# First attention: transposes of the probabilities placed between matrix products

## The edit

`pT`, `project` and `q` become generators that yield after each matmul, and `in_turn` draws from two of them alternately: transpose, product, transpose, product, until the six transposes are used up, and then the remaining six products alone. The first pair's transposes alternate with the products of `project`, the second pair's with those of `q`. The waits at the head of `project` and `q` now come after the first transpose of the pair, and the wait for the odd head's probabilities now comes after three products. The set of matmuls and every other engine's program are the same.

```diff
--- before.py
+++ after.py
@@ -13,6 +13,7 @@
 
 
 
+import itertools
 from contextlib import ExitStack
 
 import concourse.bass as bass
@@ -668,7 +669,14 @@
                                 i = pe.matmul(prep_bank[:, pr * SEQ:(pr + 1) * SEQ], w[:, k, cols], c[:, par, k, :],
                                               start=(n == 0), stop=(n == 3 * KD - 1))
                                 n += 1
-                    i.then_inc(q_mm, 1)
+                                if n == 3 * KD and pr == 1:
+                                    i.then_inc(q_mm, 1)
+                                yield
+
+                def in_turn(transposes, products):
+
+                    for _ in itertools.zip_longest(transposes, products):
+                        pass
 
                 def scores(b0, p):
                     u = b0 * QB + p
@@ -697,7 +705,9 @@
                         r = slot(p, pr, h)
                         for n, c in enumerate((0, P, 2 * P)):
                             i = pe.transpose(pT_bank[h][:, n * P:(n + 1) * P], probs[:, r, c:c + P], ident[:, :])
-                        i.then_inc(pT_mm, 1)
+                            if n == 2:
+                                i.then_inc(pT_mm, 1)
+                            yield
 
                 def values(b0, p):
                     u = b0 * QB + p
@@ -728,7 +738,9 @@
                                 i = pe.matmul(wo_bank[:, t * D:(t + 1) * D], o[:, pr, t * P:(t + 1) * P], w[:, 2 * j + pr, :],
                                               start=(j == 0 and n == 0), stop=(j == QB - 1), skip_group_check=True)
                                 n += 1
-                    i.then_inc(wo_mm, 1)
+                                if n == 12:
+                                    i.then_inc(wo_mm, 1)
+                                yield
 
                 def step(b0, r):
                     nb, npar, ok = ahead(b0, r, 1)
@@ -744,16 +756,10 @@
                         kv(nb)
                     if ok and r % QB == 3:
                         v(nb)
-                    if there(b0, r):
-                        pT(b0, r, 0)
-                    if there(b0, r - 1):
-                        if isinstance(b0, int) and b0 * QB + r - 1 == 0:
-                            pe.wait_ge(wo_low, 1)
-                        project(b0, r - 1)
-                    if there(b0, r):
-                        pT(b0, r, 1)
-                    if there(b0, r + 2):
-                        q(b0, r + 2)
+                    if there(b0, r - 1) and isinstance(b0, int) and b0 * QB + r - 1 == 0:
+                        pe.wait_ge(wo_low, 1)
+                    in_turn(pT(b0, r, 0) if there(b0, r) else (), project(b0, r - 1) if there(b0, r - 1) else ())
+                    in_turn(pT(b0, r, 1) if there(b0, r) else (), q(b0, r + 2) if there(b0, r + 2) else ())
                     if there(b0, r):
                         values(b0, r)
```

## The computation

```python
def _L0_xattn_ref(Q, K, V, W_q, W_k, W_v, W_o):
    q = (Q @ W_q).reshape(B, Sq, NUM_HEADS, D_K).transpose(0, 2, 1, 3)
    k = K @ W_k
    v = V @ W_v
    scores = jnp.einsum('bhqd,bkd->bhqk', q, k) / jnp.sqrt(jnp.float32(D_K))
    causal = jnp.tril(jnp.ones((Sq, Sk), dtype=bool))
    scores = jnp.where(causal[None, None], scores, NEG_INF)
    attn = jax.nn.softmax(scores, axis=-1)
    out = jnp.einsum('bhqk,bkd->bhqd', attn, v)
    out = out.transpose(0, 2, 1, 3).reshape(B, Sq, NUM_HEADS * D_V)
    return out @ W_o
...
x = x + jnp.tanh(g_xattn[0]) * _L0_xattn_ref(_layernorm(x, axis=-1), ctx_1024, ctx_1024, ...)
```

## Baseline

| what | value |
|---|---|
| median of 3 runs | 984.67 us (984.03 to 985.9) |
| the profiled execution's own time | 982.83 us |
| its span | 981.0 us |
| PE busy with matmuls | 878.5 us (90%) |
| PE weight loads busy | 726.3 us (74%) |
| ACT busy | 683.5 us (70%) |
| DVE busy | 626.2 us (64%) |
| POOL busy | 525.1 us (54%) |
| stretch from 200 to 400 us: PE busy | 200.00 of 200 us, granted clock 1.00 |
| same stretch: ACT, DVE, POOL busy | 157.19, 129.14, 103.03 us |

### Its profile

The page is one execution under the profiler, slowest core; times in us unless marked ns, Lnnn a source line. Parts: engine busy times, 40 slices in busy tenths (PEclk is TensorE's granted clock), DMA queues, the critical chain, the costliest instruction groups (busy, mean ns, idle before and its releaser), DMA issues. The chain is left out here.

```text
span 981.0 us, 24067 instructions
## 1 busy us (share of the span) xinstructions
PE 878.5 (90%) x7058; PEld 726.3 (74%) x7074; DVE 626.2 (64%) x2222; ACT 683.5 (70%) x1880; POOL 525.1 (54%) x992
## 2 busy tenths in 40 slices
PE   4899999999999999999995999979999776777775
PEld 4798889999888999889984455559999763444443
DVE  2566566666666666666665455356666756898894
ACT  3787777877787777877775555545555325999996
POOL 2655535555455544555444222745444834888885
PEclk9999999999999999999998899989999887999998
DMA  8100000000000000400000000001101000000001
GB/s 218 46 23 23 0 21 21 21 12 9 21 21 21 0 21 21 136 14 0 1 2 22 1 1 0 1 22 34 32 32 32 1 1 1 23 22 32 30 23 44
DMA packets 26537, 24.76 MB, mean 25 GB/s; under 512 B 5248, under 2 KB 25856, under 8 KB 26496
## 3 DMA queue, kind: packets, MB, share of 16 engines
q1 hardware_dynamic: 26208, 24.26, 8.1%
q10 hardware_dynamic: 288, 0.00, 0.0%
HBM read 20.06 MB, written 4.19 MB: 25 GB/s over the span
## 5 line engine op out<-in xcount | busy, mean ns | idle before, releaser
L383 POOL TENSOR_SCALAR probs<-probs,rowinv 128x128 f32<-128x128 f32 x256 | 96.0, 375 | 162.5 <-DVE rowinv L553 161.1
L458 ACT ACTIVATE probs<-probs,negmax 128x256 f32<-128x256 f32 x256 | 127.6, 498 | 0.0
L384 POOL TENSOR_SCALAR probs<-probs,rowinv 128x256 f32<-128x256 f32 x256 | 123.4, 482 | 0.0
L699 PE MATMUL bank<-ident,probs 128*128 128x128 f32 x768 | 107.1, 275 | 0.8 <-POOL probs L384 0.8
L547 DVE CUSTOM_DVE_ANT_0 probs<-bank,mask 128x256 f32<-128x256 f32 x256 | 107.4, 420 | 0.0
L686 PE MATMUL bank<-k_sb,q_sb 64*128 64x256 f32 (+1 forms) x1024 | 103.7, 343 | 3.0 <-ACT q_sb L449 2.3
L553 DVE RECIPROCAL rowinv<-rowsum 128x4 f32<-128x4 f32 x128 | 22.5, 175 | 128.8 <-ACT probs L458 128.8
L456 ACT ACTIVATE probs<-probs,negmax 128x128 f32<-128x128 f32 x256 | 100.5, 392 | 2.1 <-DVE negmax L547 2.1
L686 PEld LDWEIGHTS bank<-k_sb,q_sb 64*128 64x128 f32 x1024 | 87.5, 191 | 18.0 <-issue 11.6
L713 PE MATMUL bank<-probsT,v_sb 128*64 128x256 f32 (+1 forms) x1024 | 97.3, 332 | 1.3 <-DVE probsT L557 1.3
L545 DVE CUSTOM_DVE_ANT_0 probs<-bank,mask 128x128 f32<-128x128 f32 x256 | 73.3, 286 | 27.8 <-PE bank L686 26.7
(11 more groups left out here) (230 smaller groups left out, 2578.0 us busy)
## 6 DMA issues: line engine op xcount, KB each, us to landing
x_all<-in_x_dram SPq DMA_DIRECT2D x16, 256.0 KB, 2.8
ctx_sb<-in_ctx_dram SPq DMA_DIRECT2D x16, 256.0 KB, 2.9
ctx<-in_ctx_dram SPq DMA_DIRECT2D x16, 256.0 KB, 2.6
out_dram<-x_all SPq DMA_DIRECT2D x16, 256.0 KB, 2.1
raw<-in_L_xattn_W_q_dram SPq DMA_DIRECT2D x1, 1024.0 KB, 7.4
raw<-in_L_xattn_W_o_dram SPq DMA_DIRECT2D x1, 1024.0 KB, 10.1
raw<-in_L_ffn_w_gate_dram SPq DMA_DIRECT2D x1, 1024.0 KB, 7.6
raw<-in_L_ffn_w_up_dram SPq DMA_DIRECT2D x1, 1024.0 KB, 10.4
```

What stands on the lines that cost most here:

```text
L383: pool.tensor_scalar(probs[:, r, 0:P], probs[:, r, 0:P], rowinv[:, r, 0:1], 1.0, ALU.mult, ALU.mult)
L384: pool.tensor_scalar(probs[:, r, P:BLK], probs[:, r, P:BLK], rowinv[:, r, 1:2], 1.0, ALU.mult, ALU.mult).then_inc(norm_done, 1)
L458: act.activation(probs[:, r, P:BLK], probs[:, r, P:BLK], ACT.Exp, bias=negmax[:, r, 1:2], scale=-1.0, accum_out=rowsum[:, r, 1:2]).then_in ...
L699: i = pe.transpose(pT_bank[h][:, n * P:(n + 1) * P], probs[:, r, c:c + P], ident[:, :])
```

## On the chip

The kernel now needs 0.63% more time.

The changed kernel took 991.19 us (990.0 to 991.65, 4 runs) against 984.65 us before (984.03 to 985.9, 4 runs): ratio 1.0063, 95% interval 1.0046 to 1.008. It is slower, by 0.6%. A second timing of the same two kernels, made with the experiments, gave 985.89 us against 982.19 us, ratio 1.0044 (1.0025 to 1.0062). Ratios are taken between the means of the runs, so they can differ a little from the quotient of the medians.

The account below looks back on a forecast made before the run. The prediction took PE to be the bound in the first attention. It summed 984.7 us + 1 to 2.5 for slots + 2 for waits to about 988 us, range 978 to 1000 us.

Parts of the forecast that it names:

- alternating saves no slots and costs about 0.04 us a step: First attention, PE: switches replace ten transpose-to-transpose slots in each of 64 steps, adding 2 to 3 us in all.
- The strongest way to the other side: PE product slots: twelve a step shrink by 0.01 us, saving 8 us, ending at 977 us; chance of faster 0.24.
- ACT's first copy come 0.7 us later: First attention: the first pair's transposes end 0.7 us later, at 1.55 us after their start, delaying ACT's copies and `oH`.
- all but 0.05 us of the slack gone: ACT's second copy would end near 315.58 with the values wanting it at 315.63; the 0.75 us slack is gone.
- the projection want oL 0.6 us sooner: `project` wants `oL` 0.6 us sooner while `oH` is delayed too; about 0.1 us left there.
- the waits at 0 to 0.1 us a step: First attention, PE: exposed waits of 0 to 6 us in all, likeliest 0.03 us a step, 2 us.

## Review

### Why the prediction was right, and where it was not

The change is slower by 6.5 us in the first timing and 3.7 us in the second (ratios 1.0063 and 1.0044); the forecast was 988 us, 3.3 us slower. The main cause is that alternating puts the first product of each group, with the wait at its head, behind one transpose instead of six. That brings it 0.55 us forward, to where its operand or its bank is not free yet; PE runs matmuls in order, so the transposes behind it wait as well. The alternation itself accounts for about 1 us, and in the loop the late copies of the transposes for nothing. In the hardware loop (steps 1 to 56 of 64, 3.7 us slower) it is the query's product that waits: it overwrites the PSUM bank that DVE still reads for cTL or xTL, the low parts of the next sequence's inputs, in two of every four steps. With the query's products started two transposes later the loop was 2.5 us shorter, and in a kernel that alternates in the loop alone, running the query's products behind all six transposes in just these two kinds of step gave 2.85 of 3.75 us back. In the seven steps behind the loop (3.7 us slower) it is the projection's product that waits, for oL; there the late copies have a part in it, and 1.44 us are the clock.

- The forecast found that alternating saves no slots and costs about 0.04 us a step, 2 to 3 us in all. This was right in sign and too high in size. With the exposed wait taken away by grouping the query in half the steps, 0.016 us a step were left, 0.90 us over 56 steps; the third step of each sequence, where nothing waits, went from 8.014 to 8.036 us with both pairs alternated. The 0.04 us do not follow from the forecast's own figures either: ten slots that cost 0.12 in place of 0.11 us would be 0.1 us a step, and its sum then used 1 to 2.5 us where the text says 2 to 3.
- The strongest way to the other side was that a product's slot is dearer only behind another product, so that 8 us are won. It did not come; no kind of step in the loop of the changed kernel got shorter than before. The 977 us that it named also lie just outside the stated range, which began at 978.
- The forecast let ACT's first copy come 0.7 us later, and with it the second copy and `oH`, and saw all but 0.05 us of the slack gone. The shift was there: in one step 1.47 us from the first transpose to the copy where it had been 0.85, and `oH` 0.33 us later behind the values. In the loop it cost nothing, since there the values still started 0.23 us behind the second copy's end. At the end of the pipeline it did cost: in step 62, where no query products cover the second copy, the values waited 0.61 us longer for it, and in steps 60 to 62 the late `oH` made oL end 0.27 us behind the first transpose instead of 0.07 ahead of it.
- It let the projection want oL 0.6 us sooner, with about 0.1 us left. The mechanism was right, and the slack in the loop was enough; what it did not see is that the last four steps lack the preparation piece, 0.5 us of PE work ahead of the first pair. There the product waits about 0.3 us a step, by the move and the late oL together; no run separates their shares.
- It put the waits at 0 to 0.1 us a step, 2 us in all. This is the step that was mis-sized. Waits cost about 2.5 to 2.9 us in the loop. Steps 57 to 63 took 3.7 us more in the first trace: 1.7 in steps 57 to 62, nearly all of it waits, and in step 63 0.56 by the order and 1.44 by the clock, which was not in the sum at all. And the wait that the loop met, the query's for its PSUM bank, was not among those weighed: the rows read were of the late consumers of the transposes, not of what the moved products themselves wait for.

So the number owes something to luck: the 3.3 us were added up from a slot cost that was too high, waits that were too low, and without the wait that costs most in the loop. It lies just below the 3.7 us of the second timing and at half of the 6.5 of the first. One later stage scatters more than the two timings differ, 43.8 or 47.4 us in two traces of the changed kernel, with granted clocks of 0.83 and 0.77; how the timed runs divide over it was not traced. Nor is the start settled. The first values came at 35.64, 35.76 and 36.52 us in the three traces with the old order there, and at 36.55 to 37.54 us in the five with the new one. The groups do not overlap, but 0.9 us of the difference occur with the old order alone: where the first values came at 36.52, the granted clock was 0.50 at 32.4 to 35.6 us, close ahead of them, and in the other two at 27.6 to 30.8 and 28.3 to 31.5 us. So how much of the 1.26 us belongs to the change is open. Open as well is why the kernel with the alternation in the loop alone, less the query in the two kinds of step, was timed at 979.78 us, 0.4% faster than before (0.9947 to 0.9975), when its trace shows nothing in the first attention shorter.

### What to carry to other kernels

When two streams of an in-order engine are interleaved, first list the waits at the head of each stream and ask how much earlier each now comes: a wait that stood behind six instructions and never showed can hold both streams when it stands behind one. Weigh the waits of the work that is moved forward (operands and the buffer it overwrites) as well as those of the work that is moved back, and check whether what it waits for has itself become later. And look at the first and last steps of a pipeline apart from its body: they lack work that covers waits in the middle, and here the last seven steps lost as much as the 56 ahead of them (3.67 and 3.70 us; 2.2 us in the one trace in which the clock stayed up).

### What the runs showed of the hardware

- Float32 transposes and float32r products of 256 columns cost the same whether grouped or alternated: pairs start 0.23 to 0.24 us apart, 0.115 to 0.12 us a matmul, against 0.11 for a transpose behind a transpose and 0.12 for a product behind a product. The switch is free within 0.01 us.
- A product that waited for a DVE result started at a fixed distance from its end, 0.145 to 0.148 us behind xTL and 0.05 to 0.06 us behind cTL, in all 14 steps of each kind, wherever the transpose ahead of it stood. Such a lock is how a wait can be told that leaves no idle time.
- A wait of 0.1 us on PE showed here as no idle time at all, since a matmul's record of 0.27 us is longer than its slot of 0.11 us; it shows only in the distance between starts, repeated over many steps.
- The granted clock of one and the same sequence at the end of the stage was 1.00 in one trace and 0.82 in the two of the changed kernel, after the same idle times of 1.27 and 2.70 us within 0.01; the step took 8.00 us at 1.00 and 9.44 and 9.57 us at 0.82.
